# Row maxima of an attention stage seven steps ahead of the exponentials instead of eight

## The chip, the cores and the metric

One Trainium2 chip, one core of it. The metric is the device time of one execution in microseconds, the median over runs of the same kernel. The profile comes from one further execution.

## The reference

Two transformer-like layers over `x` of shape (2, 512, 512): attention, a feed-forward stage whose weights are first rounded to 16 levels per block of 64, a selective scan, and a mixture of low-rank experts, each behind a layer norm and added to `x`. What matters here is the attention: 32 query heads of 16 elements share 8 key heads, and the softmax runs over 512 keys.

```python
q = _rope(xq, cos, sin)
k = _rope(xk, cos, sin)
k = jnp.repeat(k, REP, axis=2)                     # REP = 4
v = jnp.repeat(xv, REP, axis=2)
scores = jnp.einsum('bqhd,bkhd->bhqk', q, k) / jnp.sqrt(jnp.float32(D))
probs = jax.nn.softmax(scores.astype(jnp.float32), axis=-1)
out = jnp.einsum('bhqk,bkhd->bqhd', probs, v).reshape(B, S, E)
```

## The kernel before

Every engine's program is written out by hand, with semaphores between them; each engine runs its own instructions strictly in the written order. The attention stage works on 16 groups (`NG = 16`: 2 batches times 8 key heads). A group is 4 steps (`TS_ = 4` tiles of 128 positions), so there are 64 steps; each step handles the 4 query heads (`REP = 4`) that share the key head. `n` counts groups and `t` steps in the loops of all engines.

The scores are computed twice. First with the queries as rows (`score_rows`, L1487, one bf16 matmul of 128x512 for each head and step), only so that VectorE can take the maximum of each row (`row_max`, L677) straight from two alternating PSUM banks. Later with the keys as rows (`score_cols`, L1505, two heads at a time, `q` = 0 and 1), with the negated row maxima as two more contraction rows, so that ScalarE's exponential (`exps`, L1167) needs no further subtraction; TensorE then multiplies the result with the values (`values`, L1516).

Between the two lies a chain for each group `g`:

- VectorE finishes the group's 16 row maxima in `MX`.
- GpSimd splits them into two bf16 parts (`split_max`, L1061 and L1063), which sends `ms_ready`.
- TensorE turns them into rows (`turn_max`, L1495) in bank 7 of PSUM. Bank 7 is shared with the turning of queries and keys of a later group (`turn_stack`, L1455, copied out by VectorE in `evac_stack`, L653) and of finished outputs (`turn_out`, L1525, used by VectorE in `finish`, L687 to L693). `bank7_free` (L1441) makes TensorE wait until the last user has been read.
- ScalarE copies the 8 rows to SBUF (L1234), which sends `mt_ev`.
- SyncE sends 8 small DMAs, one for each row, into partitions 96 and 97 of the query tile `QT` (L442). They are all that SyncE does during the stage.
- `score_cols` of the group waits for all 8 to land (`ld_rows`, L1500).

In the kernel before, iteration `n` of TensorE's loop (L1530) issues the row scores of group `n + 2`, the column scores of group `n`, and `turn_max(n + 1)` right behind the column scores of step `t = 1`, `q = 1`. ScalarE's copy stands in step `t = 1` too, between the two exponentials of the step (L1230). GpSimd's split of group `n + 2` stands at the end of iteration `n`, behind all 4 steps. Row maxima are therefore 8 steps ahead of the exponentials at any time, and iterations `n = -2` and `-1` hold row scores without column scores.

Besides this, ScalarE, GpSimd and VectorE use the stage to begin the rounding of the feed-forward weights: in 5 of 8 steps ScalarE has a pair of 128x1024 operations (`signs`: L1184 and L1210) between the step's first exponential and the copy, and GpSimd an addition (`sums`, L1023) before its next piece of work. The steps with a pair are `t` = 0, 2, 3 in even `n`, and `t` = 1, 3 in odd `n`. From `n = 13` on a step with a pair has the first of the two only. After the last row maximum VectorE prepares more weights (L537 to L625, in iteration `n = 15`) and adds early steps (L638, iteration 16). The feed-forward stage begins when the last `finish` is done.

Of the kernel before, what the change touches and what calls it, by code (L numbers as in the profile page):

```python
# [24 lines left out]
TS_ = S // P  # L25
# [7 lines left out]
NG = NB * KV  # L33
# [75 lines left out]
RANK = [sum(p % PER not in POOL_P for p in range(q)) for q in range(NQ + 1)]  # L109
AHEAD = {q - (2 if q % BQ_ == PER - 1 else 4): q for q in BY_POOL}  # L110
LAG = 2
GATE_U = (9, 10, 11, 13)
WO_GROUPS = [(0, (0, 1, 2, 3)), (0, (4, 5, 6, 7)), (1, (0, 1, 2, 3)), (1, (4, 5))]
WO_REST = (6, 7)
# [82 lines left out]
def build(nc, x, cst, wqkv, bqkv, w1, w2, w3, w_in, conv, wx, lnw, wdt, acol, w_out, base_w, base_b, lora_a, lora_b, out):  # L197
    ctx = ExitStack()
    with ctx:
# [10 lines left out]
        def bank(b, n=1, rows=P):  # L210
            return psum[0:rows, b * BANK:(b + n) * BANK]
# [311 lines left out]
        def _(dve):  # L523
# [58 lines left out]
            def w3_prepare(part):  # L582

                blocks = W3F.rearrange("p (n k) -> p n k", k=BLK)
                if part < 2:
                    half = slice(43 * part, 43 * part + 43)
                    dve.wait_ge(ld_w3, 16)
                    own.step(V.tensor_reduce(AM3[:, 0, half], blocks[:, half], AXX, ALU.max, apply_absolute_value=True))
                elif part == 2:
                    own.wait()  # L590
                    own.step(V.tensor_copy(AMX.rearrange("p g b -> p (g b)").rearrange("p (n k) -> p n k", k=2),
                                           AM3[:, 0, :].unsqueeze(2).broadcast_to([P, 86, 2])))
                    own.step(V.tensor_scalar(AM3[:, 1, :], AM3[:, 0, :], 0.0, None, ALU.is_equal))
                    own.wait()
                    own.step(V.tensor_tensor(AM3[:, 2, :], AM3[:, 0, :], AM3[:, 1, :], ALU.add))
                    own.wait()
                    own.step(V.reciprocal(AM3[:, 3, :], AM3[:, 2, :]))
                else:
                    half = slice(43 * (part - 3), 43 * (part - 3) + 43)
                    own.wait()  # L600
                    V.tensor_tensor(blocks[:, half], blocks[:, half],
                                    AM3[:, 3, half].unsqueeze(2).broadcast_to([P, 43, BLK]), ALU.mult).then_inc(w3_v, 1)
# [17 lines left out]
            def scaled(h):  # L620

                n = ht_rows(h)
                b3 = WR[0:n, h % RING].rearrange("p w (b k) -> p (w b) k", k=BLK)
                dve.wait_ge(am_done, h + 1)
                V.tensor_tensor(b3, b3, AM[0:n, h % RING, 3].unsqueeze(2).broadcast_to([n, 2 * E // BLK, BLK]), ALU.mult)\  # L625
                 .then_inc(nf_v, 1)
# [21 lines left out]
            def evac_stack(g, r):  # L648

                n = 3 * g + r  # L650
                dve.wait_ge(sk_tr, n + 1)
                w = 2 if r < 2 else 1
                V.tensor_copy(QT[0:KROWS, g % 4, 2 * r:2 * r + w, :],  # L653
                              bank(7)[0:KROWS].bitcast(BF16)[:, 0:w * S].rearrange("p (s t) -> p s t", s=w))\
                 .then_inc(qt_ev, 1)
# [15 lines left out]
            def row_max(g, t, j):  # L671

                if t == 0 and j == 0 and g >= 2:
                    dve.wait_ge(ms_ready, g - 1)
                n = (g * TS_ + t) * REP + j
                dve.wait_ge(max_ps, n + 1)
                V.tensor_reduce(MX[:, g % 2, t, j:j + 1], bank(n % 2), AXX, ALU.max, negate=True).then_inc(max_read, 1)  # L677
# [17 lines left out]
            for n in range(-2, NG + 2):  # L695
                if n == -1:
                    w3_prepare(4)
                for t in range(TS_):
                    for j in range(REP):
                        if 0 <= n + 2 < NG:  # L700
                            row_max(n + 2, t, j)
                        if j == 0 and t and 0 <= n + 3 < NG:
                            evac_stack(n + 3, t - 1)
                        if j == 0 and t == 0 and n == NG - 1:
                            statistics(1, 0)
                            for h in range(1, RING):
                                prepare(h)
                                scaled(h)
                        if j == 0 and t == 0 and n == NG:
                            for s in range(POOL_STEPS, EARLY_STEPS):  # L710
                                early_edge(s)
                        if j == 0 and t == 0 and 0 <= n - 2:
                            finish(n - 2)
# [204 lines left out]
            for q in range(NQ):  # L918
# [4 lines left out]
                for a in ADD_AT.get(q, ()):  # L923
                    g, t = divmod(a, TS_)
# [75 lines left out]
        def _(pool):  # L1000
# [55 lines left out]
            def split_max(g):  # L1056

                pool.wait_ge(max_read, TS_ * REP * (g + 1))
                if g >= 2:
                    pool.wait_ge(mt_tr, g - 1)  # L1060
                own.step(G_.tensor_copy(MS[:, g % 2, :, 0, :], MX[:, g % 2]))  # L1061
                own.wait()
                G_.tensor_tensor(MS[:, g % 2, :, 1, :], MX[:, g % 2], MS[:, g % 2, :, 0, :], ALU.subtract)\  # L1063
                  .then_inc(ms_ready, 1)
# [18 lines left out]
            for n in range(-3, NG + 1):  # L1083
                for t in range(TS_):
                    if 2 <= n + 4 < NG:
                        stack(n + 4, t)
                    sums(early(SLOT(n, t)), early(SLOT(n, t) + 1))
                if 0 <= n + 2 < NG:
                    split_max(n + 2)

            s0 = early(SLOT(NG, TS_))
            rstd(1)
# [50 lines left out]
        def _(act):  # L1143
# [81 lines left out]
            for n in range(-3, NG + 1):  # L1225
                for t in range(TS_):
                    if 0 <= n < NG:
                        exps(TS_ * n + t, 0)
                    signs(early(SLOT(n, t)), early(SLOT(n, t) + 1))
                    if t == 1 and 0 <= n + 1 < NG:  # L1230
                        act.wait_ge(mt_tr, n + 2)
                        if n + 1 >= 2:
                            act.wait_ge(ld_rows, ROWS_LD * n)
                        A.activation(MTS[0:2 * REP, (n + 1) % 2, :], bank(7)[0:2 * REP].bitcast(BF16)[:, 0:S], ACT.Copy)\  # L1234
                         .then_inc(mt_ev, 1)
                    if 0 <= n < NG:
                        exps(TS_ * n + t, 1)
                    if t == 0:
                        if n >= 1:
                            act.wait_ge(pv_done, TS_ * n)  # L1240
                            if n >= 3:
                                act.wait_ge(et_tr, n - 2)
                            A.activation(OS[:, (n - 1) % 2, :], bank(6), ACT.Copy).then_inc(os_ev, 1)
# [185 lines left out]
        def _(pe):  # L1429
# [51 lines left out]
            def score_rows(g, t, j):  # L1481

                pe.wait_ge(qt_ev, 3 * (g + 1))
                n = (g * TS_ + t) * REP + j
                if n >= 2:
                    pe.wait_ge(max_read, n - 1)
                T.matmul(bank(n % 2), QT[0:KROWS, g % 4, j, t * P:t * P + P], QT[0:KROWS, g % 4, REP, :],  # L1487
                         start=True, stop=True).then_inc(max_ps, 1)
# [41 lines left out]
            for n in range(-2, NG + 1):  # L1530
                if n == 0:
                    pe.wait_ge(rope_read, NT)
                    pe.wait_ge(v_done, NT)
                for t in range(TS_):
                    for j in range(REP):
                        if 0 <= n + 2 < NG:
                            score_rows(n + 2, t, j)
                        if j < 2 and 0 <= n < NG:
                            score_cols(n, t, j)
                        if j == 1 and t == 1 and 0 <= n + 1 < NG:  # L1540
                            turn_max(n + 1)
                        if j == 2 and 0 <= TS_ * n + t - 1 < TS_ * NG:
                            values(TS_ * n + t - 1)
                    if t < 3 and 0 <= n + 3 < NG:
                        turn_stack(n + 3, t)
                    if t == 3 and n >= 1:
                        turn_out(n - 1)
# [173 lines left out]

            for q in range(NQ + LAG):
                k, p = q // PER, q % PER
                for h in range(2):
                    u = 2 * q + h
                    if q >= LAG:
                        sum_states(q - LAG, h)
                    if q < NQ and p == 1 and h == 0 and k + 1 < NK:
                        delta_in(k + 1)
                    if q < NQ and u % NS in GATE_U:  # L1730
                        to_gate(k, GATE_U.index(u % NS))
                    if 2 <= u < 2 + DC:
# [108 lines left out]
```

## Time and profile before

| | us |
|---|---|
| Median of 3 runs | 1320.82 |
| The three runs | 1320.82, 1324.15, 1314.63 |
| The profiled execution | 1314.41 |
| Its span, first to last instruction | 1312.6 |
| Share of the span: TensorE, VectorE, ScalarE, GpSimd busy | 86%, 85%, 61%, 45% |

A time in a row of the timeline is counted from the start of the span. An instruction's row gives the idle time of its engine before it, and what ended it, in brackets. Where the profile names no release, it writes "issue". The attention stage's loops take roughly the stretch from 66 to 345 us.

### The profile page before, as it was taken

The page shows a single profiled execution, that of the slowest core. Times are in us where ns is not written, and L with a number is a line of the kernel's source. Part 1 is how long each engine was busy: PE and PEld are TensorE (multiplying, and loading weights), DVE is VectorE, ACT ScalarE, POOL GpSimd, SP SyncE. Part 2 cuts the span into 40 slices and gives each one's busy share as a digit, 9 for nine tenths or more (in the row PEclk, how much of TensorE's full clock was granted, in tenths as well). Part 3 has the DMA queues.
Part 4 walks back from the last instruction along what each step waited for, and adds up shares of the span by engine and source line. Part 5 has one row for each costly group of instructions (what it writes and reads, how often), then busy time and mean ns, then how long its engine had stood idle before and what let it go on. Part 6 is the DMA issues. An engine that isn't in the chain of part 4 may idle for free. (4 is left out here: it accounts for less than half of the span.)

```text
span 1312.6 us, 12034 instructions
## 1 busy us (share of the span) xinstructions
PE 1127.6 (86%) x3664; PEld 477.4 (36%) x3664; DVE 1112.3 (85%) x1274; ACT 797.1 (61%) x997; POOL 587.3 (45%) x464
## 2 busy tenths in 40 slices
PE   6869888888668789998889887889888989998998
PEld 3523333332234334443334332333333333334443
DVE  6787888888899999999867799999999999997311
ACT  1048888888698878897412567656665566543100
POOL 1686666661000000000000178999998899892000
PEclk9959999999879899998899979999999999999999
DMA  7000000000000100020000600100071012011000
GB/s 279 1 1 1 2 2 2 1 2 2 17 17 16 33 16 13 0 77 3 1 18 0 255 11 9 42 9 16 25 248 40 8 43 78 8 33 45 8 24 32
DMA packets 30991, 47.24 MB, mean 36 GB/s; under 512 B 8368, under 2 KB 16816, under 8 KB 30672
## 3 DMA queue, kind: packets, MB, share of 16 engines
q1 hardware_dynamic: 30928, 46.47, 10.5%
q8 instruction: 31, 0.51, 0.2%
q14 instruction: 32, 0.26, 0.1%
HBM read 44.10 MB, written 2.23 MB: 35 GB/s over the span
## 5 line engine op out<-in xcount | busy, mean ns | idle before, releaser
L1128 POOL TENSOR_TENSOR arena<-arena 128x1024 f32<-128x1024 f32 x128 | 300.1, 2357 | 45.9 <-DVE arena L890 44.3
L890 DVE TENSOR_TENSOR_SCAN arena<-psum,arena 128x1024 f32<-128x1024 f32 x128 | 290.2, 2277 | 3.1 <-POOL arena L1115 3.1
L1686 PE MATMUL psum<-arena 128*128 128x512 f32 x512 | 255.8, 614 | 27.0 <-POOL arena L1128 26.3
L1365 ACT ACTIVATE psum<-arena 128x512 f32<-128x512 f32 (+1 forms) x256 | 166.1, 682 | 143.4 <-DVE arena L890 142.3
L1222 ACT ACTIVATE arena<-arena 128x1024 f32<-128x1024 f32 (+2 forms) x210 | 223.1, 1106 | 46.6 <-DVE arena L734 37.4
L734 DVE SCALAR_TENSOR_TENSOR arena<-arena 128x1024 f32<-128x1024 f32 (+2 forms) x182 | 207.0, 1190 | 0.0
L677 DVE TENSOR_REDUCE arena<-psum 128x1 f32<-128x512 f32 x256 | 169.8, 685 | 40.4 <-PE psum L1487 38.0
L1006 POOL TENSOR_TENSOR arena<-arena 128x4 f32<-128x4 f32 x8 | 8.7, 1084 | 387.4 <-DVE arena L542 387.4
L1604 PE MATMUL psum<-arena 128*128 128x512 f32 (+1 forms) x352 | 162.9, 623 | 12.3 <-ACT arena L1257 12.3
L1686 PEld LDWEIGHTS psum<-arena 128*128 128x128 f32 x512 | 94.7, 193 | 170.0 <-issue 103.4
L1167 ACT ACTIVATE arena<-psum 128x1024 f32<-128x1024 f32 x128 | 126.1, 1020 | 40.2 <-PE psum L1505 40.1
L1487 PE MATMUL psum<-arena 96*128 96x512 bf16 x256 | 104.1, 414 | 19.5 <-DVE arena L677 17.0
L876 DVE TENSOR_TENSOR arena<-psum,arena 128x1024 f32<-128x1024 f32 x96 | 116.2, 1212 | 4.0 <-ACT psum L1355 2.8
L1023 POOL TENSOR_TENSOR arena<-arena 128x1024 f32<-128x1024 f32 x36 | 84.7, 2352 | 73.3 <-ACT arena L1210 73.3
L1604 PEld LDWEIGHTS psum<-arena 128*128 128x128 f32 (+1 forms) x352 | 68.9, 198 | 103.3 <-issue 103.2
L1588 PE MATMUL psum<-arena 128*128 128x512 f32 (+1 forms) x176 | 86.6, 646 | 12.0 <-issue 9.2
L1505 PE MATMUL psum<-arena 98*128 98x512 bf16 x256 | 76.9, 383 | 13.0 <-ACT arena L1167 11.2
L1115 POOL TENSOR_TENSOR arena<-arena 128x1024 f32<-128x1024 f32 x32 | 75.4, 2356 | 0.1
L1699 PE MATMUL psum<-arena 128*128 128x512 f32 x128 | 66.9, 605 | 2.1 <-DVE arena L859 2.1
L1516 PE MATMUL psum<-arena 128*32 128x512 f32 x512 | 68.3, 604 | 0.1
L1705 PE MATMUL psum<-arena 128*128 128x512 f32 x128 | 65.5, 603 | 0.0
L996 DVE TENSOR_TENSOR arena<-arena,psum 128x512 f32<-128x512 f32 x8 | 5.5, 688 | 70.3 <-PE psum L1799 70.3
(154 smaller groups left out, 1472.2 us busy)
## 6 DMA issues: line engine op xcount, KB each, us to landing
arena<-rows SPq DMA_DIRECT2D x32, 512.0 KB, 6.9
arena<-w SPq DMA_DIRECT2D x20, 256.0 KB, 3.0
arena<-w_in SPq DMA_DIRECT2D x16, 256.0 KB, 2.7
arena<-w_out SPq DMA_DIRECT2D x4, 1024.0 KB, 5.4
arena<-w SPq DMA_DIRECT2D x1, 2752.0 KB, 17.5
arena<-x SPq DMA_DIRECT2D x2, 1024.0 KB, 8.6
arena<-arena SPq DMA_DIRECT2D x128, 1.0 KB, 1.7
arena<-w_in SPq DMA_DIRECT2D x1, 2048.0 KB, 7.9
```

The lines of the kernel that those rows point to most:

```text
L677: V.tensor_reduce(MX[:, g % 2, t, j:j + 1], bank(n % 2), AXX, ALU.max, negate=True).then_inc(max_read, 1)
L734: V.scalar_tensor_tensor(acc, mark, step, acc, ALU.mult, ALU.add).then_inc(done, 2)
L876: V.tensor_tensor(DB[:, r % 2], bank(0).unsqueeze(1).broadcast_to([P, 2, S]), BR[:, 2 * p:2 * p + 2, :], ALU.mult)\
L890: V.tensor_tensor_scan(HF_[:, q % HN, :], bank(2 + 2 * (q % 2), 2), db.rearrange("p n t -> p (n t)"), 0.0, ALU.mult, ALU.add).then_inc(sca ...
L1128: G_.tensor_tensor(G[q % GN], HF_[:, q % HN, :], CR[:, 2 * p:2 * p + 2, :].rearrange("p n t -> p (n t)"), ALU.mult)\
L1167: A.activation(PR[:, step % 3, 2 * q:2 * q + 2, :], bank(2 + 2 * q, 2).rearrange("p (j t) -> p j t", j=2), ACT.Exp, scale=HD ** -0.5)\
L1222: A.activation(like(MARK[:, t % NMARK], unit), src, ACT.Sign, scale=float(SIGNS[i][0]), bias=const("edge_bias", src.shape[0])[:, i:i + 1]) ...
L1365: A.activation(psum[:, at_ + h:at_ + S], D[k % 2][:, h:S], ACT.Exp, scale=AC[:, NS * (k % DC) + n:NS * (k % DC) + n + 1]).then_inc(da_done, 1)
L1487: T.matmul(bank(n % 2), QT[0:KROWS, g % 4, j, t * P:t * P + P], QT[0:KROWS, g % 4, REP, :], start=True, stop=True).then_inc(max_ps, 1)
L1588: mm = T.matmul(bank(6 + k % 2), HT[0:n, h, i * P:i * P + P], DQ3[0:n, h, :], start=(h == lo), stop=(h == hi - 1))
L1604: mm = T.matmul(bank(2 + 2 * w + b)[0:n], DQT[:, h % 2, w, c, 0:n], XNT[:, c, b * S:b * S + S], start=(c == 0), stop=(c == EC - 1))
L1686: mm = T.matmul(bank(YS), ident, G[q % GN][:, h * S:h * S + S], start=False, stop=(p == PER - 1 and h == 1))
```

## The change

The row scores and row maxima are issued for step `4n + t + 7` instead of `4n + t + 8`, on TensorE and on VectorE. A group's row maxima now end with step `t = 0` of the iteration before its column scores, so the split, the turning and the copy each move one step later: GpSimd splits group `n + 1` behind step `t = 0` of iteration `n` (before: group `n + 2` behind step 3), TensorE turns it in step `t = 2` instead of 1, and ScalarE copies it in step `t = 2` instead of 1. SyncE's program is unchanged: it waits for the copy. Nothing is computed that was not computed before, and nothing is left out.

```diff
+LOOK = 7
@@ VectorE
-                        if 0 <= n + 2 < NG:
-                            row_max(n + 2, t, j)
+                        ahead = TS_ * n + t + LOOK
+                        if 0 <= ahead < TS_ * NG:
+                            row_max(ahead // TS_, ahead % TS_, j)
@@ GpSimd
                     sums(early(SLOT(n, t)), early(SLOT(n, t) + 1))
-                if 0 <= n + 2 < NG:
-                    split_max(n + 2)
+                    if t == 0 and 0 <= n + 1 < NG:
+                        split_max(n + 1)
@@ ScalarE
-                    if t == 1 and 0 <= n + 1 < NG:
+                    if t == 2 and 0 <= n + 1 < NG:
                         act.wait_ge(mt_tr, n + 2)
@@ TensorE
-                        if 0 <= n + 2 < NG:
-                            score_rows(n + 2, t, j)
+                        ahead = TS_ * n + t + LOOK
+                        if 0 <= ahead < TS_ * NG:
+                            score_rows(ahead // TS_, ahead % TS_, j)
                         if j < 2 and 0 <= n < NG:
                             score_cols(n, t, j)
-                        if j == 1 and t == 1 and 0 <= n + 1 < NG:
+                        if j == 1 and t == 2 and 0 <= n + 1 < NG:
                             turn_max(n + 1)
```

## Rows read from the trace of the kernel before

**Rows 1.** Part 1 of the page: busy time, share of span, instructions.

```profile
PE 1127.6 (86%) x3664; PEld 477.4 (36%) x3664; DVE 1112.3 (85%) x1274; ACT 797.1 (61%) x997; POOL 587.3 (45%) x464
```

**Rows 2.** Windows (engine busy, PEclk, DMA share, GB/s): before and within the attention loop.

```profile
66.00:102.00 36.00, 25.76 (x93) 10.30 (x92) 30.09 (x43) 18.78 (x20) 28.81 (x38) 0.50 0.01 1
104.00:340.00 236.00, 206.21 (x1338) 74.08 (x1337) 200.59 (x327) 199.31 (x223) 130.84 (x201) 1.00 0.01 2
```

**Rows 3.** Waits from 104 to 340: who for whom, total us, times, longest.

```profile
PEld psum L1505 <- DMA arena<-arena: 10.0, 11, 1.2
...
ACT arena L1167 <- PE psum L1505: 33.1, 32, 1.6
...
DVE arena L677 <- PE psum L1487: 31.3, 58, 0.8
```

**Rows 4.** Timeline of TensorE, groups 7 and 8 (start, us, line, [idle, releaser]).

```profile
209.81 0.60 PE L1505 MATMUL psum<-arena 98*128 98x512 bf16 x2
...
226.25 0.61 PE L1505 MATMUL psum<-arena 98*128 98x512 bf16 x2 [0.33 <-DMA arena<-arena]
...
231.06 0.59 PE L1505 MATMUL psum<-arena 98*128 98x512 bf16 x2
232.15 0.38 PE L1495 MATMUL psum<-arena 128*8 128x128 bf16 x4 [0.49 <-DVE arena L653]
232.46 0.39 PE L1487 MATMUL psum<-arena 96*128 96x512 bf16 x1
...
234.67 0.59 PE L1505 MATMUL psum<-arena 98*128 98x512 bf16 x2
...
242.05 0.59 PE L1505 MATMUL psum<-arena 98*128 98x512 bf16 x2
```

**Rows 5.** Timeline of ScalarE, groups 7 and 8.

```profile
217.92 0.57 ACT L1234 ACTIVATE arena<-psum 8x512 bf16<-8x512 bf16 x1
...
232.56 0.59 ACT L1234 ACTIVATE arena<-psum 8x512 bf16<-8x512 bf16 x1 [0.29 <-PE psum L1495]
...
235.37 1.02 ACT L1167 ACTIVATE arena<-psum 128x1024 f32<-128x1024 f32 x1 [1.31 <-PE psum L1505]
236.28 1.14 ACT L1184 ACTIVATE arena<-arena 128x1024 f32<-128x1024 f32 x1
...
238.27 1.92 ACT L1167 ACTIVATE arena<-psum 128x1024 f32<-128x1024 f32 x2
```

**Rows 6.** SyncE's eight DMAs from 216 to 226; landing times of all 128.

```profile
218.52 4.93 SPq L442 DMA_DIRECT2D arena<-arena  x8
...
DMA to landing us min/median/max: 1.6/1.7/3.3
```

**Rows 7.** Timeline of VectorE, group 8: finish and copy out of bank 7.

```profile
226.64 0.25 DVE L687 RECIPROCAL arena<-psum 128x16 f32<-128x16 f32 x1
...
231.21 0.68 DVE L653 COPY arena<-psum 96x1024 bf16<-96x1024 bf16 x1
```

**Rows 8.** Timeline of GpSimd, SyncE and TensorE at the stage's start.

```profile
87.64 0.19 POOL L1061 CAST arena<-arena 128x16 bf16<-128x16 f32 x1
...
90.11 5.03 SPq L442 DMA_DIRECT2D arena<-arena  x8
...
98.00 1.06 PE L1505 MATMUL psum<-arena 98*128 98x512 bf16 x2
```

**Rows 9.** Timeline of TensorE from group 13 to the stage's end.

```profile
306.54 0.59 PE L1505 MATMUL psum<-arena 98*128 98x512 bf16 x2
...
320.06 1.03 PE L1505 MATMUL psum<-arena 98*128 98x512 bf16 x4
...
331.68 1.04 PE L1505 MATMUL psum<-arena 98*128 98x512 bf16 x4
...
343.38 0.63 PE L1525 MATMUL psum<-arena 128*128 128x128 f32 x4 [1.31 <-DVE arena L689]
```

## The prediction

> **What bounds the kernel now.** I read the page's busy times first [rows 1]: TensorE and VectorE are near the top over the whole span, but that is a mean over stages, and the change touches the attention stage alone. The windows come next [rows 2]: from 104 to 340 us TensorE is busy 206.2 of 236 us, VectorE 200.6 and ScalarE 199.3. None is full. Each is idle for 30 to 37 us, 2.0 to 2.5 us in a group of 16.1 us (two groups go from 209.81 to 242.05 [rows 4]). Then the waits of this stretch [rows 3]: ScalarE waits 33.1 us for column scores and VectorE 31.3 us for row scores, so the three hand work round in a ring, on TensorE's order. The row to look at is the first: column scores already wait 10.0 us in 11 places for the small DMAs. The chain behind a group's row maxima arrives with almost nothing to spare: group 8's first column scores, at 226.25, were released by a DMA [rows 4].
>
> **The chain's fixed part.** From ScalarE's copy to the landing of the last row: the copy takes 0.57 to 0.59 us [rows 5], the first DMA is issued 0.03 us behind it (217.92 + 0.57 against 218.52 [rows 5, 6]), eight issues take 4.93 us, so the last one starts about 4.4 us behind the first, and it lands 1.7 us later [rows 6]. That is 6.1 us from the copy's end. The change moves it one step later, and no part of it gets shorter. What hid it was the step that is taken away.
>
> The Trainium skill (DMA: Bandwidth & Descriptors, on the anatomy of one DMA) has about 2.0 us as the fixed cost of a DMA, mostly the wait for the receipt of the write. This chain's median is 1.7 us; by the page's figure each group's wait would be 0.3 us longer, and the whole sum an estimated 4 to 5 us larger.
>
> **Even groups** (group 8; all times from the group's first column scores, C, at 226.25). The new place of the turning is behind the column scores of step 2. In the old order these start at 234.67, which is +8.4. The turning now stands behind the scores at 231.06 and holds the next row score until 232.46, since it waits for VectorE's copy out of bank 7, which runs to 231.89 [rows 4, 7]. Without it that row score can follow at about 231.6, so step 2 begins near +7.6. Its exponential starts 0.7 us later, +8.3, and the pair of weight operations 0.9 us after that, +9.2 (235.37 and 236.28 against 234.67). In even groups this pair stands ahead of the copy in its new step. It takes 2.0 us (236.28 to 238.27 [rows 5]). So the copy starts at +11.2 and ends at +11.8, and the last row lands at **+18.0** (rounded up). TensorE itself is back for the next group sooner, at about 15.5 (half of 32.24 is 16.1, less most of the 0.9 us that the turning no longer holds it up). So it stands some 2.5 us. Before, the group took 15.8 (226.25 to 242.05).
>
> **Odd groups.** They follow such a stall, in which ScalarE and VectorE work off what they were behind; VectorE's `finish`, which delays the row scores in the old order (from 226.64 [rows 7]), falls into it. No pair stands in step 0 or ahead of the copy, but one stands in step 1. With exponentials of 1.0 us each, the copy of the outputs 0.6 us and step 1 of TensorE at about +3.3: two exponentials to +2.7, the output copy to +3.3, the exponential of step 1 from +4.0 to +5.0, the pair to +7.0, the next exponential to +8.0. The column scores that turn on it start at +8.2, the turning follows at +8.6, the copy runs from +9.1 to +9.7, and the last row lands at **+15.8**. In the old order: 16.4 (209.81 to 226.25). A pair of groups therefore takes 33.8 instead of 32.24 us: of a stall of 2.5 and some 1.5 us, more than half is paid back from the idle time above.
>
> **The sum.** Groups 0 to 12 go from 98.00 to 306.54, 208.5 us [rows 8, 9]. Seven even ones at 18.0 and six odd ones at 15.8 make 220.8: **+12.3**. In groups 13 and 14 there are no stacks to turn and a lone weight operation of half a pair, 1.0 us. Group 13 took 13.5 (306.54 to 320.06); by the same steps its copy ends at +8.2 and the landing is at +14.3: **+0.8**. Group 14 took 11.6 (320.06 to 331.68) and gets a weight operation ahead of the copy, which ends at about +9.0; landing +15.1: **+3.5**. At the end, TensorE's last turning at 343.38 had waited for VectorE [rows 9]; it is later now than VectorE's work needs, **-0.5**. At the start one step of row maxima, four of about 0.7 us, no longer stands before the first column scores. But these wait for the chain: the split at 87.64 now stands behind one more piece of GpSimd's stack (1.3 us), the turning and the DMAs (first at 90.11, all issued at 95.14) move as much, and the rows land near 97.7 instead of the 98.00 of the column scores [rows 8]: **-0.3**, where 2.8 us were to be had. Rows that land late (up to 3.3 us instead of 1.7 [rows 6]) were mostly hidden and no longer are: bounded by 0 and by the 1.6 us in three groups, I take **+3**. The sum is **+19 us**: 1314.41 becomes 1333, the span 1331.4. The three runs have a mean 5.5 us above the profiled execution, so I forecast **1339**.
>
> The other moves cost nothing. GpSimd's split now stands behind step 0; the maxima it needs end at about +3.5, in even groups an addition delays it to about +7, and the turning asks for it at +8.6 or later. If that cover were gone, everything behind it on GpSimd (the stack of a group 4 ahead) would wait too, which TensorE needs most of a group later. The turning of the stack in step 2 waits for the copy, as that of step 1 did before, so the row scores of step 3 start near +12 in even groups; they lie inside the landing's time.
>
> **Rivals.** *A, nothing is paid back.* The engines keep the old pace and each group has its bare stall: even groups, copy to 238.9 [rows 5], landing 245.0 against 242.05, 2.9 us; odd ones some 2. For: the ring has no spare buffers. Against: 2.0 to 2.5 us idle in each group on all three engines. 16 times 2.5 is 40: 1360. *B, all is paid back.* The stall is taken from the same idle time, and the group is limited by what it was before: 1316 to 1326. Against: the even chain of 18.0 contains no wait that another engine could shorten. *C, faster.* TensorE loses 0.9 us in each group to the turning in step 1; if the landing came before TensorE is back, 14 groups would gain some 0.7 us each, and the start 2.8: 13 us, 1307. This decides if the time from the copy's end to the last landing is below 3.7 us (15.5 less 11.8); it is 6.1 [rows 6]. *D, the clock.* The granted clock is 1.00 (2.4 GHz) from 104 to 340 and 0.50 (1.2 GHz) from 66 to 102, where TensorE's work came in with longer waits [rows 2]. If the stalls bring 1.2 GHz back in every fourth group, column scores take 1.06 instead of 0.60 (98.00 against 209.81 [rows 8, 4]), a group some 10 us more, 40 in all: 1379. The Trainium skill (TensorE: Matmul & The Clock Gate, on HAM oscillation) describes such a cooling by DMA waits that recur with every tile; against it, no wait of up to 1.2 us [rows 3] lowered the clock here.
>
> **How the numbers follow.** My case has a chance of 0.64, B 0.16, A 0.10, D 0.05, C 0.05. The range of my case alone is 1327 to 1352 (+7 to +32 on the mean of the runs: the even groups 0.7 us shorter, or the odd ones a stall of 1 us more and all late landings). To leave out no more than 2 in 10 it has to take in B: 1318 to 1354. About 1%, 13 us, is what a measurement of this kernel can tell from no change. Faster by that: half of C, 0.03. Within it: B, the rest of C, and the fifth of my case below 1334: 0.31. Slower: 0.66.
>
> **What would show it.** Right: column scores of step 0 waiting for a DMA in nearly every group, 2 to 3 us in front of odd ones' start and 1 to 2 in front of even ones'; groups alternating between 18 and 15.8 us; the copy behind the weight pair in even groups; no late split on GpSimd; the clock unchanged; the feed-forward stage shifted as a whole. Wrong: no DMA wait above 1 us (B or C), a period of 18 us or more for both kinds (A), 0.50 of the clock between 104 and 340 (D).

## The result and the profile after

The changed kernel takes 1347.11 us (median of 4 runs, 1344.72 to 1355.75), the kernel before 1317.95 us (4 runs, 1314.63 to 1324.15). The ratio is 1.0228, with a 95% interval of 1.019 to 1.0266: slower by some 30 us. The profiled span is 1343.8 us against 1312.6, 31.2 us more.

Part 1 and the clock line of part 2 of the page after, beside [rows 1]:

```profile
PE 1142.0 (85%) x3664; PEld 480.8 (36%) x3664; DVE 1114.8 (83%) x1274; ACT 799.3 (59%) x997; POOL 587.0 (44%) x464
...
PEclk9958998899988889999899979999989999999999
```

The instructions are the same in number, and VectorE, ScalarE and GpSimd are busy for the same time within 2.5 us. So nothing is done twice; the engines wait longer. TensorE's 14 us more go with a lower clock, as the windows show (columns as in [rows 2]): the same matmuls take longer. At the start it is 0.50 as before; within the loop it is now 0.94 instead of 1.00:

```profile
66.00:102.00 36.00, 22.55 (x78) 8.50 (x79) 25.14 (x37) 16.96 (x17) 28.59 (x36) 0.50 0.01 1
107.00:345.00 238.00, 197.91 (x1224) 71.21 (x1224) 183.92 (x290) 181.35 (x200) 128.64 (x197) 0.94 0.01 2
```

The waits from 104 to 372 us (as [rows 3]), for TensorE's weight loads and its matmuls:

```profile
PEld psum L1507 <- DMA arena<-arena: 35.2, 15, 3.7
...
PE psum L1507 <- DMA arena<-arena: 29.5, 15, 3.3
```

L1507 is the column score (L1505 before). TensorE now stands before it 15 times for a DMA, once in front of each group from 1 to 15, 29.5 us in all. Before, from 104 to 340 us, its matmuls did so 3 times (the row in [rows 3] is that of the weight loads):

```profile
PE psum L1505 <- DMA arena<-arena: 1.7, 3, 0.7
```

The timeline of TensorE, groups 3 to 6, beside [rows 4]:

```profile
154.47 1.03 PE L1507 MATMUL psum<-arena 98*128 98x512 bf16 x2 [2.14 <-DMA arena<-arena]
...
171.80 0.60 PE L1507 MATMUL psum<-arena 98*128 98x512 bf16 x2 [1.23 <-DMA arena<-arena]
...
180.93 0.38 PE L1497 MATMUL psum<-arena 128*8 128x128 bf16 x4 [0.49 <-DVE arena L654]
...
189.48 0.60 PE L1507 MATMUL psum<-arena 98*128 98x512 bf16 x2 [2.13 <-DMA arena<-arena]
...
205.18 0.61 PE L1507 MATMUL psum<-arena 98*128 98x512 bf16 x2 [1.23 <-DMA arena<-arena]
```

The waits alternate: 2.1 us behind an even group, 1.2 us behind an odd one. Four are longer: 3.1, 3.3, 2.3 and 2.9 us in front of groups 1, 7, 8 and 15. Group 4 lasts 17.68 us (171.80 to 189.48), group 5 15.70 us. In front of group 3 the same two matmuls take 1.03 us instead of 0.60: there the clock is at 1.2 GHz, and group 3 lasts 17.33 us although it is odd. ScalarE and SyncE for groups 4 and 5, beside [rows 5, 6]:

```profile
179.88 1.02 ACT L1169 ACTIVATE arena<-psum 128x1024 f32<-128x1024 f32 x1 [1.16 <-PE psum L1507]
180.81 1.14 ACT L1186 ACTIVATE arena<-arena 128x1024 f32<-128x1024 f32 x1
181.84 1.04 ACT L1212 ACTIVATE arena<-arena 128x1024 f32<-128x1024 f32 x1
182.79 0.57 ACT L1236 ACTIVATE arena<-psum 8x512 bf16<-8x512 bf16 x1
...
198.47 0.59 ACT L1236 ACTIVATE arena<-psum 8x512 bf16<-8x512 bf16 x1 [0.18 <-PE psum L1497]
```

```profile
183.38 4.92 SPq L443 DMA_DIRECT2D arena<-arena  x8
```

In the even group the pair of weight operations runs from 180.81 to 182.88 ahead of the copy; the copy ends at 183.36, the eight issues last to 188.30, and TensorE goes on at 189.48: 6.1 us behind the copy's end. In the odd group no pair stands ahead of the copy, and ScalarE was idle for 0.18 us until the turning was done. The start and the end of the stage, beside [rows 8, 9]:

```profile
85.67 1.09 PE L1457 MATMUL psum<-arena 128*96 128x128 bf16 x8 [2.65 <-POOL arena L1056]
...
92.59 0.59 PE L1497 MATMUL psum<-arena 128*8 128x128 bf16 x4 [1.04 <-DVE arena L654]
...
100.03 1.04 PE L1507 MATMUL psum<-arena 98*128 98x512 bf16 x2 [1.88 <-DMA arena<-arena]
...
331.80 0.89 PE L1507 MATMUL psum<-arena 98*128 98x512 bf16 x2 [2.13 <-DMA arena<-arena]
...
348.18 0.60 PE L1507 MATMUL psum<-arena 98*128 98x512 bf16 x2 [1.23 <-DMA arena<-arena]
...
362.87 1.46 PE L1507 MATMUL psum<-arena 98*128 98x512 bf16 x3 [2.89 <-DMA arena<-arena]
...
375.15 0.66 PE L1527 MATMUL psum<-arena 128*128 128x128 f32 x4 [0.72 <-ACT arena L1245]
```

From these rows the whole difference can be placed. The first column scores come at 100.03 instead of 98.00 (+2.0). Groups 0 to 12 take 231.8 instead of 208.5 us (+23.2), group 13 takes 16.4 instead of 13.5 (+2.9), group 14 14.7 instead of 11.6 (+3.1), and from there to the last turning 12.3 instead of 11.7 us (+0.6). That is 31.8 us; the span grew by 31.2. So the feed-forward stage and all behind it are only shifted, to within 0.6 us.

### The profile page after: what moved, and what is told of

It is laid out like the page before. It is cut to its first block and busy times, and to the rows that moved or that the text cites. A ratio compares the mean times of both kernels' runs of the same rounds, so it can differ in the third digit from the quotient of the medians.

```text
span 1343.8 us, 12034 instructions
## 1 busy us (share of the span) xinstructions
PE 1142.0 (85%) x3664; PEld 480.8 (36%) x3664; DVE 1114.8 (83%) x1274; ACT 799.3 (59%) x997; POOL 587.0 (44%) x464
## 5 line engine op out<-in xcount | busy, mean ns | idle before, releaser
L1607 PE MATMUL psum<-arena 128*128 128x512 f32 (+1 forms) x352 | 163.9, 626 | 12.3 <-ACT arena L1259 12.2
L1507 PE MATMUL psum<-arena 98*128 98x512 bf16 x256 | 83.1, 410 | 40.7 <-DMA arena<-arena 31.4
L1489 PE MATMUL psum<-arena 96*128 96x512 bf16 x256 | 107.6, 428 | 8.6 <-DVE arena L678 8.5
L1518 PE MATMUL psum<-arena 128*32 128x512 f32 x512 | 73.0, 644 | 0.1
```

What stands on the lines that cost most here:

```text
L1607: mm = T.matmul(bank(2 + 2 * w + b)[0:n], DQT[:, h % 2, w, c, 0:n], XNT[:, c, b * S:b * S + S], start=(c == 0), stop=(c == EC - 1))
```

## The experiments

Three theories were open. **L**: the rows of maxima land too late, since the chain of turning, copy and eight DMAs has lost the step that hid it. **M**: the row maxima themselves come too late, so TensorE and VectorE lose their lead. **C**: beyond the waits, a part of the loss is the clock. In each experiment below, a median of the kernel before on the same chip stands beside: 1316.89 us for the first four, 1315.41 for the other four.

**e1: the chain alone one step later.** Row maxima eight steps ahead and split as before; two lines differ from the kernel before.

```diff
-                    if t == 1 and 0 <= n + 1 < NG:          # ScalarE: copy
+                    if t == 2 and 0 <= n + 1 < NG:
-                        if j == 1 and t == 1 and 0 <= n + 1 < NG:   # TensorE: turn_max
+                        if j == 1 and t == 2 and 0 <= n + 1 < NG:
```

> The kernel before (row maxima eight steps ahead, split where it was) with the turning and ScalarE's copy alone moved one step later. Theory L (the rows land too late: the chain of turning, copy and eight DMAs has lost the step that hid it): the same DMA waits of 1.2 and 2.1 us per group as in the changed kernel, group periods of 17.7 and 15.7 us, 25 to 35 us more than before (ratio 1.019 to 1.027). Theory M (the row maxima themselves come too late, TensorE and VectorE lose their lead): no loss, -3 to +5 us.

1355.98 us, ratio 1.0268 (1.0206 to 1.0329). Waits of TensorE from 107 to 372 us, and its timeline over two groups:

```profile
PE psum L1505 <- DMA arena<-arena: 32.2, 15, 3.3
```

```profile
176.34 0.39 PE L1505 MATMUL psum<-arena 98*128 98x512 bf16 x1 [1.23 <-DMA arena<-arena]
...
194.03 0.39 PE L1505 MATMUL psum<-arena 98*128 98x512 bf16 x1 [2.14 <-DMA arena<-arena]
...
211.36 0.39 PE L1505 MATMUL psum<-arena 98*128 98x512 bf16 x1 [1.23 <-DMA arena<-arena]
```

The full loss and more (39 us by the medians, where 25 to 35 were expected), with the same waits of 1.23 and 2.14 us, without any change to the row maxima. Its even groups last 17.69 us as there (176.34 to 194.03), its odd ones 17.33 (194.03 to 211.36) where nothing else was late. Here every odd group from 1 to 13 met the lower clock, which in the changed kernel groups 5 and 11 did not.

**e2: the maxima alone one step later.** The changed kernel, with turning and copy back in step 1. For that, GpSimd's split also goes ahead of the step's addition.

```diff
+                    if t == 0 and 0 <= n + 1 < NG:
+                        split_max(n + 1)
                     sums(early(SLOT(n, t)), early(SLOT(n, t) + 1))
-                    if t == 0 and 0 <= n + 1 < NG:
-                        split_max(n + 1)
...
-                    if t == 2 and 0 <= n + 1 < NG:          # ScalarE: copy
+                    if t == 1 and 0 <= n + 1 < NG:
-                        if j == 1 and t == 2 and 0 <= n + 1 < NG:   # TensorE: turn_max
+                        if j == 1 and t == 1 and 0 <= n + 1 < NG:
```

> The changed kernel (row maxima seven steps ahead) with the turning and the copy back in step 1; for that, GpSimd splits the maxima ahead of the step's addition instead of behind it. Theory L: the rows land about 12 us behind a group's first column scores, long before TensorE asks for the next, no DMA waits; the time of before, -5 to +5 us. Theory M: the loss stays, +20 us or more.

1319.32 us, ratio 1.001 (0.9981 to 1.0039): the time of before. TensorE's matmuls waited once for a DMA from 107 to 372 us:

```profile
PE psum L1507 <- DMA arena<-arena: 0.7, 1, 0.7
```

e1 and e2 split the change in two, and all of the loss is in the chain's half. M falls. Nor is it the later split on GpSimd: e1 leaves the split where it was and has the loss, and e3 and e7 below keep it late and do not.

**e3 and e7: the same late chain, made shorter.** The changed kernel with two DMAs of four rows (e3), or four of two rows (e7), in place of eight.

```diff
-        ROWS_LD = 2 * REP * 16
+        ROWS_LD = 2 * 16
...
-                    for j in range(REP):
-                        sp.dma_start(QT[KROWS + m:KROWS + m + 1, g % 4, j, :],
-                                     MTS[REP * m + j:REP * m + j + 1, g % 2, :]).then_inc(ld_rows, 16)
+                    sp.dma_start(QT[KROWS + m:KROWS + m + 1, g % 4, 0:REP, :],
+                                 MTS[REP * m:REP * m + REP, g % 2, :]).then_inc(ld_rows, 16)
```

> The changed kernel with two DMAs of four rows each in place of eight of one row. Theory L: the last row lands about 2.4 us behind the copy's end instead of 6.1 (one issue of 0.6 us, 1.7 us to land), at +14.3 in even and +12 in odd groups; TensorE comes back at about 15.5, so no DMA wait and no lowered clock; 1304 to 1318 us, at least 28 us below the changed kernel. Theory M: 1340 us and more, as the changed kernel.

> The changed kernel with four DMAs of two rows each. The last row lands about 3.6 us behind the copy's end (three issues of 0.62 us and 1.7 us), at about +15.2 in even and +13.3 in odd groups; TensorE is back at +15.2 to +15.5. Theory L: waits of 0 to 0.4 us in even groups, none in odd ones; the time of before, 1314 to 1322 us, like two DMAs. A cost in proportion to the number of DMAs would give half of the loss, about +14 us.

e3: 1317.5 us, ratio 0.9994 (0.9966 to 1.0023). e7: 1316.5 us, ratio 0.9987 (0.9954 to 1.0019). The window of e3 and its waits, then those of e7:

```profile
107.00:345.00 238.00, 206.40 (x1344) 74.90 (x1343) 207.13 (x334) 202.08 (x224) 129.28 (x199) 1.00 0.01 2
```

```profile
PE psum L1506 <- DMA arena<-arena: 1.2, 1, 1.2
```

```profile
107.00:345.00 238.00, 205.37 (x1335) 74.12 (x1334) 206.86 (x335) 201.58 (x224) 128.37 (x196) 1.00 0.01 2
```

```profile
PE psum L1507 <- DMA arena<-arena: 1.9, 2, 1.2
```

Both take the whole loss back, and the clock is 1.00 again. That four DMAs do as well as two shows that it is not a cost by the number, of which half would be left with four (some 14 us): the rows only have to land before TensorE comes back. In e7 the four issues end 2.4 us behind the copy's end (175.27 against 172.89), so with a landing of 1.7 us, as measured for eight, the last row is there after an estimated 3.6 us. That is early enough where 6.1 is not.

**e4: work for TensorE inside the waits.** The changed kernel with extra matmuls ahead of a group's first column scores, into a bank that these overwrite.

```diff
             def score_cols(g, t, q):
+                if g and t == 0 and q == 0:
+                    pe.wait_ge(exp_done, 2 * g * TS_ - 1)
+                    for i in range(9 if g % 2 else 5):
+                        T.matmul(bank(2), QT[0:KROWS, g % 4, REP, 0:P], QT[0:KROWS, g % 4, 0, :], start=True, stop=True)
                 pe.wait_ge(ld_rows, ROWS_LD * (g + 1))
```

> The changed kernel with 9 (ahead of odd groups) or 5 (ahead of even groups) extra bf16 matmuls of 128x512 in front of a group's first column scores, into a bank that these overwrite: about 1.9 and 1.1 us of TensorE work inside the DMA waits of 2.1 and 1.2 us. Theory C (the part of the loss beyond the waits is the clock, which falls to 1.2 GHz behind the waits): no 0.50 in the granted clock between 107 and 345 us, odd groups all at 15.7 us, 8 to 14 us below the changed kernel, 15 to 22 us above before. If the clock is not what makes some odd groups 17.3 us: the time of the changed kernel or up to 5 us more.

1337.53 us, ratio 1.0145 (1.0094 to 1.0196): 9.6 us below the changed kernel, with more work on TensorE. All four runs (up to 1343.67 us) lie below all four of the changed kernel (from 1344.72 us), though the intervals of the two ratios just overlap. The window, and the first column scores of groups 3 to 5:

```profile
107.00:345.00 238.00, 215.03 (x1364) 80.17 (x1361) 191.81 (x305) 187.91 (x208) 130.09 (x202) 1.00 0.01 2
```

```profile
153.88 0.39 PE L1511 MATMUL psum<-arena 98*128 98x512 bf16 x1 [0.19 <-DMA arena<-arena]
...
169.59 0.39 PE L1511 MATMUL psum<-arena 98*128 98x512 bf16 x1
...
187.28 0.39 PE L1511 MATMUL psum<-arena 98*128 98x512 bf16 x1 [0.19 <-DMA arena<-arena]
```

The clock is 1.00 throughout. Odd group 3 lasts 15.71 us instead of 17.33, even group 4 17.69 as in the changed kernel. So the even groups' length is the chain's, whatever TensorE does meanwhile, and what odd group 3 had above 15.7 was the clock. Groups 9 to 12 were 0.5 to 1.1 us longer each, with waits of 0.7 to 1.3 us beyond the filling: there rows landed late.

**e5: the copy ahead of the weight pair.** Only the order on ScalarE within step 2.

```diff
-                    signs(early(SLOT(n, t)), early(SLOT(n, t) + 1))
                     if t == 2 and 0 <= n + 1 < NG:
                         ...
+                    signs(early(SLOT(n, t)), early(SLOT(n, t) + 1))
```

> The changed kernel with ScalarE's copy ahead of the pair of weight operations in step 2 instead of behind it. In even groups the copy then ends near +10.2 instead of +11.6 and the rows land at about +16.2; odd groups have no pair there and stay. Theory L (with the pair as a part of the late chain): even groups 16.2 to 16.5 us instead of 17.7, odd ones 15.7, a wait for the DMAs of about 1 us in both, fewer falls of the clock; 12 to 20 us below the changed kernel, 5 to 15 above before. If the pair were not on the path: no change.

1330.39 us, ratio 1.0086 (1.005 to 1.0122), 16.7 us below the changed kernel. ScalarE in an even group, then TensorE over an even (from 166.32) and an odd group:

```profile
174.41 1.02 ACT L1169 ACTIVATE arena<-psum 128x1024 f32<-128x1024 f32 x1 [1.15 <-PE psum L1507]
175.87 0.59 ACT L1235 ACTIVATE arena<-psum 8x512 bf16<-8x512 bf16 x1 [0.44 <-PE psum L1497]
176.36 1.13 ACT L1186 ACTIVATE arena<-arena 128x1024 f32<-128x1024 f32 x1
```

```profile
166.32 0.39 PE L1507 MATMUL psum<-arena 98*128 98x512 bf16 x1 [1.23 <-DMA arena<-arena]
...
182.57 0.39 PE L1507 MATMUL psum<-arena 98*128 98x512 bf16 x1 [0.30 <-DMA arena<-arena]
...
199.03 0.39 PE L1507 MATMUL psum<-arena 98*128 98x512 bf16 x1 [1.22 <-DMA arena<-arena]
```

The even group falls from 17.68 to 16.25 us, and its wait to 0.30: 1.4 us of the pair's 2.07 were on the path. The odd group, expected at 15.7, came to 16.46. The reason is VectorE's `finish` (L688 here). In the changed kernel it began at 188.00, inside the long wait, and no row score of the odd group's first step waited for VectorE. In e5 the wait is too short to hold it; rows of VectorE, then of TensorE:

```profile
182.92 0.25 DVE L688 RECIPROCAL arena<-psum 128x16 f32<-128x16 f32 x1
...
185.71 0.38 PE L1489 MATMUL psum<-arena 96*128 96x512 bf16 x1 [0.62 <-DVE arena L678]
```

TensorE now waits 0.62 us for a row maximum that stands behind `finish`, and the column scores of step 1 start 4.05 us behind those of step 0 (186.62 against 182.57) instead of 3.29 (192.77 against 189.48). Of the 1.4 us, 0.76 are given back.

**e6 and e8: without the change's loss, which parts are worth keeping?** e6 is the kernel before with two DMAs. e8 is e1 with two DMAs: maxima eight steps ahead, turning and copy in step 2.

> The kernel before with two DMAs of four rows each in place of eight. Theory L: the chain is hidden there already but for a few late rows; 0 to 3 us less, groups of 16.0 and 16.3 us as before. If the eight DMAs cost more than their wait (ring, memory): more than 3 us less.

> Row maxima eight steps ahead as before, turning and copy in step 2, two DMAs of four rows. With two DMAs the changed kernel's groups took 15.6 and 15.9 us instead of 16.0 and 16.3, since the turning meets a column score that waits anyway, but VectorE's work behind the last row maximum came 2.7 us later at the end. With the maxima eight ahead that end is as before, so 3 to 7 us below before (ratio 0.995 to 0.998), the fastest of all. If the shorter groups came from the lead of seven and not from the turning's place: the time of before.

e6: 1319.25 us, ratio 1.0023 (0.9996 to 1.0049), no gain; the chain was hidden there. e8: 1313.05 us, ratio 0.9958 (0.9935 to 0.9982), the fastest of all: 5.5 us below before by the ratio, but only 2.4 us by the medians, and 34 us below the changed kernel. Its column scores over two groups:

```profile
179.17 0.59 PE L1504 MATMUL psum<-arena 98*128 98x512 bf16 x2
...
195.03 0.59 PE L1504 MATMUL psum<-arena 98*128 98x512 bf16 x2
...
210.96 0.60 PE L1504 MATMUL psum<-arena 98*128 98x512 bf16 x2
```

31.79 us for two groups, against 32.24 before. The later turning is worth 0.2 us a group once the rows land in time, some 2.2 us over groups 0 to 12 (206.3 against 208.5); what more the ratio has is not placed. The lead of seven brings nothing that can be seen: e3 differs from e8 by it (and the place of the split that goes with it), and its groups 0 to 12 take 206.4 us, as long as e8's. Its ratio is 0.9994 against 0.9958, but the intervals overlap. What the traces show is e3's tail, where VectorE is later. Its work behind the last row maximum begins 7.9 us ahead of the last group's column scores (at 330.55) and the last `finish` starts 15.1 us behind them, against 10.2 and 12.4 us in e8 (331.36): 2.7 us. VectorE's rows of e3, then of e8 (columns as in [rows 7]):

```profile
322.67 2.46 DVE L537 BATCH_NORM_STATS2 arena<-arena 128x6 f32<-128x512 f32 x4
...
345.65 0.26 DVE L687 RECIPROCAL arena<-psum 128x16 f32<-128x16 f32 x1 [0.81 <-PE psum L1526]
```

```profile
321.19 2.46 DVE L536 BATCH_NORM_STATS2 arena<-arena 128x6 f32<-128x512 f32 x4
...
343.73 0.26 DVE L686 RECIPROCAL arena<-psum 128x16 f32<-128x16 f32 x1 [0.35 <-PE psum L1524]
```

VectorE's work between these two rows takes some 23 us in both (322.67 to 345.65, 321.19 to 343.73), and in its order the statistics stand behind the last row maximum.

## Why the prediction was right, and where it was wrong

The forecast was slower, 1339 us in a range of 1318 to 1354; it came to 1347.11. The chain, the wait and the place where it falls were as described. One part of the loss was priced at nothing in the sum: the lowered clock. That the result still lies inside the range is in part luck, as its upper end had been set for longer stalls in odd groups and for late rows, and the clock filled it.

- **The chain's fixed part, 6.1 us.** Right: 183.36 to 189.48. e3 and e7 show that it is the cause, by cutting only this part. The landing's median is 1.7 us after the change as before, so the 4 to 5 us more that were estimated for a landing of 2.0 did not come.
- **Even groups at 18.0, odd ones at 15.8 us.** Right in size and in kind: 17.68 and 15.70 at full clock (groups 4 and 5). The pair ahead of the copy took 2.07 us for the 2.0 assumed, and e5 shows it on the path, and `finish` falling into the stall. More than half of the bare stall is paid back, as the step said: a pair of groups costs 1.1 us more than before, not the 4.9 of rival A. The old lengths of 15.8 and 16.4 us that the step starts from are those of groups 7 and 8, with a late row between them; elsewhere even groups took 16.3 us (161.26 to 177.54) and odd ones 15.95 (177.54 to 193.50). The sum of a pair is the same.
- **Groups 0 to 12, +12.3, and +3 for late rows.** These came to +23.2 together. Seven groups of 17.68 and six of 15.70 would make 218.0, +9.4. Late rows cost 2.8: from the copy's end to the next group's first column scores went 6.6, 7.3 and 7.2 us in front of groups 1, 7 and 8, and 6.1 in front of the others. The second term was right, the first 2.9 us too large (0.3 in each even group, 0.1 in each odd one). The remaining 11.0 us were not in the sum: 1.3 in group 0, which begins at the low clock of the start, and 9.8 in groups 1, 3 and 9 (17.3 us each), 7 and 8 (19.3 and 20.0 us), each of which ran in part at 0.50. With the clock held up, e4 took 223.5 us (100.89 to 324.40) for the same groups, 8.3 less than here, although its late rows cost 4.3 us, 1.5 more: 9.8 again.
- **Rival D, the clock, at 0.05 and as a case of its own.** This is the step that failed. The clock unchanged stood among the signs of being right, and 0.50 between 104 and 340 us was the sign of D. D was priced as every fourth group at 1.2 GHz throughout, 40 us, and set against the forecast as an alternative. It happened beside it and in small pieces: 0.50 in 27 of the 238 us from 107 to 345, some 1.6 us in each of groups 1, 3, 9 and 13, 2.3 and 2.6 in groups 8 and 7, 9.6 us by the medians of e4 and the changed kernel. The argument against it, that waits of up to 1.2 us had not lowered the clock before, was about shorter waits than the 2.5 us that the forecast itself made. The Trainium skill (TensorE: Matmul & The Clock Gate, on HAM oscillation) has the mechanism, a clock that falls over DMA waits that recur; the trace agrees, with 1.03 us for a 0.60 us pair right behind a wait of 2.14. It does not fall behind every such wait, as the last section shows.
- **Groups 13 and 14, +0.8 and +3.5.** Group 14 right (+3.1). Group 13 came to +2.9, again with the clock down at its start (0.89 us for the pair at 331.80); in e4 it took 14.8 us, +1.3.
- **The end, -0.5.** +0.6: the clock was down at 362.87 too, where the first three matmuls took 1.46 us. That this is the whole of it was not tested.
- **The start, -0.3.** +2.0, of which 0.2 lie ahead of the stage. The delay of GpSimd's split was right, but not what else the order of TensorE does: the turning of group 2's stack now stands ahead of group 1's row scores, and waits for GpSimd until 85.67, 2.65 us. The row scores are queued behind it, so the turning of group 0's maxima comes at 92.59 instead of 88.88. That is read from the trace; no run tested it alone.
- **Rivals A, B, C.** A is out: groups alternate between 17.7 and 15.7 at full clock. B is out with the waits. C's condition, a landing within 3.7 us of the copy, was met by e3, e7 and e8 (an estimated 2.4 to 3.6 us): the gain in their traces is 0.2 us a group, not 0.7, and only e8's time shows one.

## What to carry to other kernels

A step of slack is worth what it hides: before a producer is moved nearer to its consumer, add up the fixed chain between them (here 6.1 us, of which 4.4 went by until the last of eight small DMAs was issued) and hold it against the time that is left. Where the lead must shrink, shorten the chain first, by fewer and larger DMAs (the whole loss here) and by putting its short copy ahead of longer work in the queue (more than half of it). And where a forecast makes TensorE wait again and again, add a lowered clock to its price instead of setting it aside as another case.

## What was not expected of the hardware

The clock's falls did not follow the waits strictly: behind waits of 2.13 us group 5 ran at full clock (0.60 us for the pair at 189.48), group 13 did not (0.89 us at 331.80). And with matmuls of no use inside each wait (1.24 us for the five at 168.20, 2.10 for the nine at 184.98 in e4) the clock stayed at 1.00 from 107 to 345 us, and the kernel was 9.6 us faster than without that work.
